# Recommender tower: one-hot lookups with the one-hot as moving operand, and the batch in two halves

### What does this kernel compute?

```python
# 39 fields, batch 512; tbl_f is (rows_f, 64), rows_f is 1000 or 1250 (29 small fields) or 12500 or 125000 (10 large)
e = stack([tbl_f[ids[:, f]] for f in range(39)], axis=1)     # 512 x 39 x 64
s = sum(e, axis=-1)                                          # 512 x 39
z = s[:, ROW] * s[:, COL]                                    # all 741 pairs of fields
h = concatenate([z, dense_ctx], axis=1)                      # 512 x 757
h = maximum(h @ W_top1 + b_top1, 0)                          # 757 x 512
h = maximum(h @ W_top2 + b_top2, 0)                          # 512 x 256
y = h @ W_top3                                               # 256 x 1
```

### Which lines change?

The row numbers come to the core already repeated over partitions, so the digits are computed in place and the rearranging DMA is gone; block masks are made by matmuls, like the one-hots, in four extra units. Lookups are turned: the row sums are stationary (32 columns a field) and the one-hot is moving (512 columns), so fields lie on partitions; one masking product and one collecting matmul a group replace masking, block sums and turns. Row sums of two fields of six groups are folded on TensorE; ScalarE sums no rows any more. Pairs are ordered by arrival in seven chunks. Large fields are gathered for tiles 0 and 1 first, then field by field for tiles 2 and 3; the first half of the batch goes through layers 1 to 3 before the second ends. The diff, cut to its core (removed functions stand in the kernel above):

```diff
+SLOT = 32
+GROUP_SIZE = [4, 4, 4, 3, 4, 4, 4, 2]
...
+CHUNK_PAIRS = [105, 128, 128, 128, 128, 86, 38]
...
+STEPS = [((0,), 0, BATCH, 0), ((1,), 0, BATCH, 1), ((2,), 0, BATCH, 2), ((3, 4), 0, HALF, 3), ((5, 6), 0, HALF, 3),
+         ((3,), HALF, HALF, 4), ((4,), HALF, HALF, 5), ((5,), HALF, HALF, 6), ((6,), HALF, HALF, 7)]
+STAGES = 8
...
+UNITS = [("fields", 0, 0), ("fields", 0, 2), ("blocks", 0), ("fields", 1, 0), ("fields", 1, 2), ("fields", 2, 0),
+         ("fields", 2, 2), ("blocks", 1), ("fields", 3, 0), ("fields", 3, 2), ("fields", 4, 0), ("fields", 4, 2),
+         ("blocks", 2), ("fields", 5, 0), ("fields", 5, 2), ("fields", 6, 0), ("fields", 6, 2), ("blocks", 3),
+         ("fields", 7, 0)]
...
+        row_w = sb("row_w", [P, GROUPS, P], bf16)
...
+        row_parts = sb("row_parts", [P, NS, SLOT], bf16)
...
+                if len(issued) >= 4:
+                    sp.wait_ge(issued[-4], 16)
...
+            sp.dma_start(gid_sb[:, :], gather_ids).then_inc(gid_loaded, 16)
+            sp.dma_start(rid_sb[:, :], row_ids).then_inc(rid_loaded, 16)
+            load_tables(0, 0)
...
+            for t in range(2):
                 for n in range(NL):
...
+                    gather(t, n, rows_gathered[0])
+            for k, (n0, n1) in enumerate(LATE_FIELDS):
+                for n in range(n0, n1):
+                    for t in (2, 3):
+                        gather(t, n, rows_gathered[1 + k])
...
+            def make_row_weights(g):
+                nc.scalar.activation(row_w[:, g, :], bconsts_sb[:, B_COEF:B_COEF + P], ACT.Copy,
+                                     scale=consts_sb[:, F_DELTA + g:F_DELTA + g + 1]).then_inc(row_w_ready, 1)
...
+                if UNITS[u][0] == "fields":
+                    _, g, j = UNITS[u]
+                    f, n = GROUP_FIRST[g] + j, min(2, GROUP_SIZE[g] - j)
+                    nc.scalar.activation(onehot[:, f:f + n, :], h1_ps[:, bank:bank + n, :], ACT.Relu,
+                                         bias=consts_sb[:, F_ROW_BIAS:F_ROW_BIAS + 1]).then_inc(units_evicted, 1)
+                else:
+                    g = 2 * UNITS[u][1]
+                    nc.scalar.activation(mask[:, g:g + 2, :], h1_ps[:, bank:bank + 2, :], ACT.Relu,
+                                         bias=consts_sb[:, F_BLOCK_BIAS:F_BLOCK_BIAS + 1]).then_inc(units_evicted, 1)
...
+            def unit(u):
+                bank = 2 * (u % 2)
+                if u >= 2:
+                    pe.wait_ge(units_evicted, u - 1)
+                if UNITS[u][0] == "fields":
+                    _, g, j = UNITS[u]
+                    pe.wait_ge(row_w_ready, g + 1)
+                    for n in range(min(2, GROUP_SIZE[g] - j)):
+                        rows = slice(SLOT * (j + n), SLOT * (j + n + 1))
+                        last = nc.tensor.matmul(h1_ps[:, bank + n, :], row_w[rows, g, :], row_query[rows, :],
+                                                start=True, stop=True)
+                else:
+                    g = 2 * UNITS[u][1]
+                    if g == 0:
+                        pe.wait_ge(block_query_ready, 1)
+                        pe.wait_ge(bconsts_loaded, 16)
+                    for n in range(2):
+                        at = B_BLOCK + (g + n) * P
+                        last = nc.tensor.matmul(h1_ps[:, bank + n, :], bconsts_sb[0:2 * NS, at:at + P],
+                                                block_query[:, :], start=True, stop=True)
+                last.then_inc(units_made, 1)
...
+                for k in range(first, end):
+                    last = nc.tensor.matmul(pair_ps[:, g % 2, 0:(b - a) * SLICE], ident_f,
+                                            tables_sb[:, a:b, k * SLICE:(k + 1) * SLICE],
+                                            start=(k == 0), stop=(k == FOLDS - 1))
...
             def lookups(g):
...
+                if g % 2 == 0:
+                    pe.wait_ge(row_parts_ready, g // 2 + 1)
+                pe.wait_ge(units_evicted, ONEHOTS_BY[g])
                 if g >= 1:
...
+                nc.tensor.matmul(turn_ps[:, :], bconsts_sb[0:rows, at:at + P], masked[0:rows, g % 4, :],
+                                 start=(g == 0), stop=(g == GROUPS - 1), skip_group_check=True).then_inc(collected, 1)
...
+                for t in range(2):
+                    at = (0 if k == 0 else HALF) + t * P
+                    last = nc.tensor.matmul(turn_ps[:, at:at + P], large_parts[:, k, t, :], ident_b,
+                                            start=False, stop=True, skip_group_check=True)
...
+                    for h in range(at // HALF, (at + w) // HALF):
+                        for m in range(HIDDEN1 // P):
+                            last = nc.tensor.matmul(
+                                h1_ps[:, 2 * h + m // 2, (m % 2) * HALF:(m % 2 + 1) * HALF],
+                                w1_sb[0:rows, c, m * P:(m + 1) * P], z[0:rows, c, h * HALF:(h + 1) * HALF],
+                                start=(c == 0 and m % 2 == 0), stop=(c == CHUNKS - 1), skip_group_check=True)
...
+            pe.wait_ge(zeros_set, 1)
+            keep_warm(18)
+            pe.wait_ge(row_query_ready, 1)
+            unit(0)
+            unit(1)
+            fold(0, 0, 2)
+            unit(2)
+            fold(0, 2, FOLDS)
+            unit(3)
+            unit(4)
+            fold(1, 0, 2)
+            unit(5)
+            fold(1, 2, FOLDS)
+            unit(6)
+            unit(7)
             lookups(0)
...
+            fold(2, 0, 2)
+            unit(8)
             lookups(1)
...
+            collect(0)
+            fold(2, 2, FOLDS)
+            unit(9)
+            collect(1)
+            unit(10)
+            fold(3, 0, 2)
+            unit(11)
+            fold(3, 2, FOLDS)
+            unit(12)
+            unit(13)
             lookups(2)
...
+            unit(14)
+            lookups(3)
+            collect(2)
+            unit(15)
+            fold(4, 0, FOLDS)
+            collect(3)
+            unit(16)
+            fold(5, 0, FOLDS)
+            unit(17)
             pe.wait_ge(sel_loaded[0], 16)
...
+            pe.wait_ge(folds_summed, FOLDED)
             select(0)
...
+            unit(18)
...
+            layer1(1, during_layer1_1)
             select(2)
...
+            place(0)
+            pe.wait_ge(sel_loaded[2], 16)
+            layer1(2, lambda i: i == 3 and select(3))
+            layer1(3, lambda i: i == 1 and select(4))
+            layer1(4, lambda i: i == 3 and (place(1), select(5)))
+            pe.wait_ge(w2_loaded, 16)
+            layer1(5)
+            layer2(0)
+            place(2)
             select(6)
...
+            layer3(0)
+            layer1(6)
+            place(3)
             select(7)
...
+            layer1(7)
+            place(4)
             select(8)
...
             layer1(8)
...
+            layer2(1)
+            layer3(1)
...
+                nc.vector.tensor_tensor(masked[0:rows, g % 4, :], look_ps[0:rows, :], mask[0:rows, g, :], ALU.mult)\
+                  .then_inc(masked_ready, 1)
...
+            nc.vector.memset(zeros[:, :], 0.0).then_inc(zeros_set, 1)
+            step(nc.vector.memset(row_sums[:, :, :], 0.0))
+            step(nc.vector.memset(row_parts[:, :, :], 0.0))
+            step(nc.vector.memset(large_parts[:, :, :, :], 0.0))
+            dve.wait_ge(rid_loaded, 16)
             dve.wait_ge(consts_loaded, 16)
...
+            link(nc.vector.tensor_scalar(row_digit[:, :], rid_sb[:, :], shift, low_bits, ALU.logical_shift_right,
+                                         ALU.bitwise_and))
+            link(nc.vector.tensor_scalar(row_factor[:, :], row_digit[:, :], consts_sb[:, F_SQ:F_SQ + 1],
+                                         consts_sb[:, F_SQ + 1:F_SQ + 2], ALU.mult, ALU.add))
+            nc.vector.tensor_tensor(row_query[:, :], row_factor[:, :], row_digit[:, :], ALU.mult)\
+              .then_inc(row_query_ready, 1)
+            sum_rows(0)
+            dve.wait_ge(bid_loaded, 16)
+            link(nc.vector.tensor_scalar(block_digit[:, :], bid_sb[:, :], 7, None, ALU.logical_shift_right))
+            link(nc.vector.tensor_scalar(block_factor[:, :], block_digit[:, :], consts_sb[0:2 * NS, F_BSQ:F_BSQ + 1],
+                                         consts_sb[0:2 * NS, F_BSQ + 1:F_BSQ + 2], ALU.mult, ALU.add))
+            nc.vector.tensor_tensor(block_query[:, :], block_factor[:, :], block_digit[:, :], ALU.mult)\
+              .then_inc(block_query_ready, 1)
```

More of the change, by code:

```diff
@@ L56 @@
-CHUNK_PAIRS = [105, 128, 128, 128, 128, 124]
+SLOT = 32
+GROUP_SIZE = [4, 4, 4, 3, 4, 4, 4, 2]
+GROUPS = len(GROUP_SIZE)
+GROUP_FIRST = [sum(GROUP_SIZE[:g]) for g in range(GROUPS + 1)]
+GROUP_BLOCKS = [BLOCKS[SMALL[GROUP_FIRST[g]]] for g in range(GROUPS)]
+FIRST_BLOCK = [sum(BLOCKS[f] for f in SMALL[:n]) for n in range(NS + 1)]
+ALL_BLOCKS = FIRST_BLOCK[-1]
+FOLDED, SLICE = 6, 16
+FOLDS = DIM // SLICE
+PLACE = {f: 12 * g + SPLIT * j for g in range(GROUPS) for j, f in enumerate(SMALL[GROUP_FIRST[g]:GROUP_FIRST[g + 1]])}
```

(237 more changed lines are left out.)

557 lines of the change are left out of this document (214 added, 343 removed).

### Where does the old version spend its time?

One profiled execution on the slowest core, in us unless ns is written; L12 is line 12 of the kernel. 1 busy time (PEld: TensorE's weight loads), 2 busy tenths in 40 slices (PEclk: granted clock), 3 DMA queues, 4 the chain that ended last, 5 costly groups with the idle time before them and its releaser, 6 DMA issues.

```text
span 127.0 us, 1185 instructions
## 1 busy us (share of the span) xinstructions
PE 85.6 (67%) x419; PEld 46.5 (37%) x419; DVE 42.5 (33%) x99; ACT 34.2 (27%) x97; POOL 40.0 (31%) x47
## 2 busy tenths in 40 slices
PE   5960999920000000002999999999999999999993
PEld 2320116600000000000276466394556776687430
DVE  0934710000000000510480731596199767104021
ACT  4000751000000000004843336580576533211021
POOL 5777778787877777700000000000000000000000
PEclk9999655555555555555555555555999999999999
DMA  4989998797999611100000000000000000000000
GB/s 110 359 98 340 351 370 282 211 341 238 348 324 305 230 29 28 24 10 0 5 0 0 0 0 0 0 3 0 8 0 0 0 0 0 5 0 0 0 0 1
DMA packets 5343, 12.76 MB, mean 100 GB/s; under 512 B 1480, under 2 KB 1864, under 8 KB 5338
## 3 DMA queue, kind: packets, MB, share of 16 engines
q1 hardware_dynamic: 3908, 11.31, 26.9%
q0 software_dynamic: 1280, 1.31, 4.1%
q10 hardware_dynamic: 150, 0.07, 0.2%
HBM read 12.60 MB, written 0.00 MB: 99 GB/s over the span
## 4 chain that ended last, share of the span: by engine, by line
PE 52%; another core or an unknown queue 31%; DMA 5%; DVE 3%; issue 3%; ACT 2%; SPq 2%
PE h_ps L421 17%; PE h_ps L352 9%; PE pair_ps L366 7%; DMA query<-digits 5%; PE turn_ps L375 3%; PE h_ps L366 3%; PE look_ps L432 3%; PE turn_ps L432 3%; PE pair_ps L406 2%; PE look_ps L388 2%; ACT onehot L282 2%; PE h_ps L442 1%; PE turn_ps L395 1%; DVE row_sums L541 1%
## 5 line engine op out<-in xcount | busy, mean ns | idle before, releaser
L266 POOL DMA_INDIRECT gathered<-large,ids_sb x40 | 38.3, 959 | 13.2 <-issue 11.9
L352 PE MATMUL h_ps<-query,quad_w_sb 3*128 3x512 bf16 x29 | 14.6, 598 | 36.8 <-ACT onehot L282 32.8
L282 ACT ACTIVATE onehot<-h_ps,consts_sb 128x1024 bf16<-128x1024 f32 (+1 forms) x15 | 16.2, 1084 | 60.5 <-remote 39.2
L421 PE MATMUL h_ps<-z,w_sb 128*128 128x128 f32 (+5 forms) x104 | 25.7, 386 | 0.0
L569 DVE TENSOR_TENSOR masked<-look_ps,mask 128x480 f32<-128x480 f32 (+1 forms) x7 | 4.3, 620 | 42.8 <-remote 35.8
L352 PEld LDWEIGHTS h_ps<-query,quad_w_sb 3*128 3x128 bf16 x29 | 1.9, 103 | 42.1 <-ACT onehot L282 34.6
L421 PEld LDWEIGHTS h_ps<-z,w_sb 128*128 128x128 f32 (+2 forms) x104 | 15.8, 196 | 3.6 <-issue 1.0
L375 PE MATMUL turn_ps<-zeros 128*128 128x512 bf16 x36 | 14.0, 536 | 1.3 <-POOL zeros L259 1.3
L366 PE MATMUL pair_ps<-tables_sb,consts_sb 128*128 128x128 f32 (+1 forms) x48 | 14.4, 469 | 0.6 <-issue 0.6
L541 DVE TENSOR_REDUCE row_sums<-tables_sb 128x16 f32<-128x1024 f32 (+4 forms) x11 | 12.8, 1165 | 4.4 <-DMA tables_sb<-tables 3.7
L366 PEld LDWEIGHTS pair_ps<-tables_sb,consts_sb 128*128 128x128 f32 x48 | 11.3, 325 | 7.5 <-issue 7.5
(11 more groups left out here) (44 smaller groups left out, 49.6 us busy)
## 6 DMA issues: line engine op xcount, KB each, us to landing
tables_sb<-tables SPq DMA_DIRECT2D x6, 640.0 KB
tables_sb<-tables SPq DMA_DIRECT2D x3, 768.0 KB, 9.5
tables_sb<-tables SPq DMA_DIRECT2D x3, 512.0 KB
w_sb<-w SPq DMA_DIRECT2D x6, 256.0 KB
gathered<-large,ids_sb POOLq DMA_INDIRECT x40
tables_sb<-tables SPq DMA_DIRECT2D x2, 320.0 KB
w_sb<-w SPq DMA_DIRECT2D x1, 512.0 KB
sel_sb<-selectors SPq DMA_DIRECT2D x1, 256.0 KB
```

Of the source, the lines that this page charges most:

```text
L266: pool.indirect_dma_start(out=gathered[:, t, n, :], out_offset=None, in_=large[n], in_offset=bass.IndirectOffsetOnAxis(ap=gather_ids[:, k: ...
L282: nc.scalar.activation(onehot[:, 2 * u:2 * u + fields, :], quad_banks(u)[:, 0:fields, :], ACT.Relu, bias=one_minus_sq).then_inc(onehots_re ...
L352: last = nc.tensor.matmul(quad_banks(u)[:, f % 2, :], quad_w_sb[:, :], query[:, f * BATCH:(f + 1) * BATCH], start=True, stop=True)
L421: last = nc.tensor.matmul(h1_ps[:, m, t0 * P:t1 * P], w1_sb[0:rows, c, m * P:(m + 1) * P], z[0:rows, c, t0 * P:t1 * P], start=(n == 0), st ...
```

### How fast was the old version?

| | |
|---|---|
| median of 3 runs | 129.86 us (129.15 to 130.88) |
| profiled execution, own time | 128.85 us |
| its span in the trace | 127.0 us |
| granted TensorE clock, mean | 0.704 |
| PE busy | 85.6 us |
| VectorE, ScalarE, GpSimd busy | 42.5, 34.2, 40.0 us |
| moved by DMA | 12.76 MB |

### Faster or slower?

Run time went up by 8.7%.

The changed kernel takes 142.01 us (median of 10 runs, 139.95 to 144.16) against 129.31 us for the kernel before (10 runs, 128.67 to 130.88): ratio 1.0875, 95% interval 1.0819 to 1.0931. The ratio compares only the runs in each kernel's faster state, by which the change costs 11.3 us; the medians, over all runs, differ by 12.7 us. The profiled execution took 141.39 us, its span is 139.6 us, 12.6 us more than before, the mean granted clock 0.768.

What follows compares the result with a forecast made beforehand. The prediction took two serial stretches as the bound: a 38.81 us ScalarE and VectorE pause, then about 68.5 us of nearly unbroken TensorE work. It summed 129.9 - 4 + 6 - 19.4 = 112 us, range 84 to 134.

Steps and rivals of the forecast that it cites:

- the sum: Whole-kernel time estimate: 129.9 - 4 + 6 - 19.4 = 112 us.
- 4 us off the start: At the kernel's start, removing the 6.51 us rearranging DMA was counted as saving 4 us.
- the pause: ScalarE and VectorE standing still in the middle of the one-hot stage, 38.81 us from 19.61 us on.
- The pause ends with the gathers and won't vanish: One-hot stage: the 40 gathers keep their pace, so the 38.81 us pause was not expected to vanish.
- Half of the pause, 19.4 us: One-hot stage: earlier units and fewer instructions would put the kernel further along or shorten the pause, saving 19.4 us.
- Six us more of TensorE work behind the pause: Behind the pause: 29 lookups of 512 columns, 17.3 us in place of 4.3 us, netted to 6 us more.
- The layers' work stays: End of the kernel: layers 2 and 3 for the first half move earlier, but their TensorE work stays.
- 134 us, if the pause stays whole: Pause whole until 58 us, extra work behind it at half clock: 129.9 - 2 + 6; slower by over 2%: 0.28.
- 92 us, if the pause vanished wholly: One-hot stage: without any pause, about 92 us for the kernel, less with lookups that overlap.
- 27 us at half clock: Kernel before, from 58.44 us on: TensorE's first 27 us of a nearly unbroken 68.5 us run at half clock.

### Why was the prediction wrong?

The forecast was 112 us and faster; measured were 142.0 us and slower by 8.75%.

**The main cause of the loss is the stage of pairs and layers.** From the first layer 1 product to the end the kernel before needs 39.5 us and the changed one 54.0 us, 14.5 us more; the stage in front of it gives 2.2 us back, and the two profiled spans differ by 12.6 us. Taking the ten large fields of the second half in one step in place of four brought the ratio to the kernel before from 1.0875 down to 1.050; making six chunks of pairs out of seven, to 1.029. So two thirds of the loss are shown to come from these two choices. With both undone the stage still takes 47.7 us: TensorE is busy for 40.6 us against 38.5 us and idle for 7.1 us against 1.0 us. The traces show steps of 256 columns there, each behind a chain of placement, copy, selection, copy and product (in the changed kernel 1.91 us before 1.99 us of work), that don't cover each other. That they make the remaining 2.9 points, 3.8 us, is a reading of the traces and wasn't tested part by part; putting the layers back to the whole batch as well took 134.6 to 140.7 us over four runs, which settles nothing.

In the terms of the sum: the forecast took 4 us off the start and 19.4 us off the pause, and added 6 us of work behind it. In the trace the pause ends 0.3 us later than before, the way from there to layer 1 is 2.2 us shorter, and the layer stage, which the sum left as it was, is 14.5 us longer. Without the 19.4 us the sum gives 131.9 us; the 10 us still missing up to 142.0 us come from that stage.

Point by point:

- *The pause ends with the gathers and won't vanish.* Right. Without gathers the kernel before took 96.2 us in place of 130.5 us, and with 20 of 40 gathers the changed kernel's pause ended at 32 us in place of 58.7 us.
- *Half of the pause, 19.4 us, is saved because the new kernel starts earlier.* This step failed, and it turned the sign. ScalarE resumed at 58.73 us after the change and at 58.44 us before it. The one-hot products did start earlier, at 6.68 us in place of 12.52 us, but the pause took that back, and the 4 us counted off the start with it: at its end 11 of 19 evictions were left, before the change 11 of 15. The prediction itself said that the number and pace of gathers stay; with that the end of the pause was fixed, and only the work left behind it could count. No row of the trace before supported the "half".
- *Six us more of TensorE work behind the pause, from lookups of 512 columns.* The lookups were mis-sized. The sum took 29 times 598 ns, 17.3 us; measured were 4.3 us, the same as the 116 narrow lookups. Four with 32 output columns each overlap: one takes 0.53 us on average, four together 0.62 us. The Trainium skill says under TensorEngine Tiling (Array Packing), Tiling Modes, that with 128 rows and 32 columns the array holds four tiles; the trace agrees. From the end of the pause to the end of the kernel TensorE was busy for 64.3 us after the change and 64.7 us before it, so the 6 us did not arise; its idle time there grew from 2.4 to 15.2 us.
- *The layers' work stays.* This step failed, too, and it is the larger part of what the sum missed. The prediction said it of layers 2 and 3, and put layer 1 and the steps in front of it at nothing. The seventh chunk stands in the diff and costs as much as a full one, 1.99 us for each half, though it has 38 pairs; layer 1 went from 25.7 to 30.9 us busy. And the serial steps at the end were taken as free, as if they would still wait for gathers. In the trace the last gather is issued at 52.35 us and the last of these steps starts at 129 us: the order made for late arrivals only cost time here, as the arrivals were early.
- *134 us, if the pause stays whole and lookups, masks and the seventh chunk run behind it at half clock.* This was the strongest way to the other side. It was right that the pause would stay whole, and it named the seventh chunk. But 6 us was too little for all of it, and half clock was the wrong reason: the granted clock was 0.92 in the layer stage, where the 14.5 us are.
- *92 us, if the pause vanished wholly.* The sum gives 93.1 us. Without gathers the changed kernel had no pause and took 106.3 us, for the same missing term.
- *After the pause, 27 us at half clock in the kernel before.* By the trace it was 30 us: the granted clock is 0.50 up to 88 us. Nothing in the sum rests on it.

### What carries over to other kernels?

Ask of every early start whether something with a fixed end lies between it and the finish: here a pause tied to the last gather swallowed 5.8 us. Splitting a stage to meet late arrivals pays only if the arrivals are what it waits for; look up when the last one comes (here it was issued at 52 us and its rows were summed at 127 us) before paying with shorter, dependent steps. Price a chunk by its passes, not its filled rows, and count for each step the copies and products that no other matmul covers.

### What did the hardware show?

While indirect DMAs were issued from GpSimd every 1.25 us, work of ScalarE and VectorE that waited for TensorE began 5 to 38 us after the matmuls before it, from about 20 us on; TensorE's own work that waited for VectorE or ScalarE began within 0.2 us. With 40 gathers this lasted to 58 us, with 20 to 32 us, with none it didn't occur: 34.3 us of 130.5 in the kernel before. Whether TensorE's signals are late, or its results, or the two waiting engines themselves are held up, by the loading of their code for one, the traces don't tell: in that stretch ScalarE and VectorE waited for nothing else that had not long been done. Code loading in itself isn't enough for it: the page of the changed kernel without gathers has the same instruction queues and no hole.

```profile
q8 instruction: 2, 0.03, 0.1%
q14 instruction: 2, 0.02, 0.0%
```

The Trainium skill, Runtime: NRT & Kernel Launch, section Instruction fetch mechanics, calls the cost of crossing a block of code mostly hidden; the run without gathers agrees, and no run here tests it while gathers run.
